# The prefix's keys and values formed in fp32 from the raw weights, four column-tiled products at a time

## The chip, the cores and the metric

The kernel runs on the 8 cores of one Trainium2 chip. Each core takes 16 of the 128 sequences and a copy of all weights; the cores exchange nothing. A core has TensorE (PE), VectorE (DVE), ScalarE (ACT), GpSimd (POOL) and SyncE (SP), each with its own in-order queue, joined by semaphores. The metric is the device time of the slowest core in microseconds.

## What is computed

A conditioning layer, an attention block with ten prefix tokens from an adapter, a LoRA product and a quantised feed-forward product. The part that the change touches is the prefix:

```
x = x + attn(cond(x, ...), w_attn, w_proj, adapter_wte, gating)
x = x + ffn(cond2(x, weight, adapter_ids), ...)

qkv  = einsum('btc,oc->bto', x, w_attn);            q, k, v  = split(qkv)     # 32 heads of 16
aqkv = einsum('btc,oc->bto', adapter_wte[None], w_attn); _, ak, av = split(aqkv)  # 10 prefix rows
y = softmax(rope(q) rope(k)^T / sqrt(16) + causal) v
y = y + gating * softmax(rope(q) ak^T / sqrt(512)) av
out = einsum('btc,oc->bto', y, w_proj)
```

`ak` and `av` are 10 x 512 each. They don't depend on the tokens.

## The kernel before

A core's 16 sequences of 32 tokens are four tiles (`TILES`) of 128 rows; the 512 channels are four chunks (`KC`) of 128. Each engine's program is written out by hand in the order in which it runs, and semaphores named in `names` join them (`done(engine, name, t)` waits for tile t).

**Loads.** SyncE issues all input loads on one queue, in the order of lines 220 to 234: the integers, the tiles of x (`load_x`) mixed with the four chunks of the attention weight (`load_wq`, 768 KB each, into `wq_raw`, which is a view of the tile `lora`), then the adapter's rows `ad` (512 rows of 10 numbers), the gate, the projection weight, the feed-forward weight and scales. `lora` later holds the fetched LoRA weights in five slots; the first three overlie `wq_raw`.

**Before tile 0's attention.** TensorE runs `hidden(0)`, `hidden(1)`, `condition(0)`, `hidden(2)`, `condition(1)`, `hidden(3)`, `condition(2)`, `condition(3)` (lines 464 to 471). `hidden(t)` makes the hidden layer, ScalarE applies gelu (`activate`), `condition(t)` makes the conditioned input. VectorE adds a bias (`a_out`), GpSimd masks it (`mask_a`), ScalarE and GpSimd split it in a high and a low part (`ath`, `atl`). ScalarE's program mixes this with `wq_high(c)`, which rounds a weight chunk to the high part as it lands; its first gelu stands behind `wq_high(0)`. VectorE makes the low part (`wq_low`). Every attention product is three products: high times high, high times low, low times high (`passes`).

**The prefix.** Behind `queries_keys(0)` (24 products) and `values(0)` (12), `prefix` (line 298) forms the prefix's keys (10 rows) and values (the ten rows repeated for eight heads, 80 rows) by 24 products of 512 columns from split copies of the adapter rows (`adrep`), which VectorE makes in `constants_on_chip` (lines 677 to 684). The keys are copied (`keep_prefix_keys`), turned (`turn_prefix_keys`) and placed by VectorE's `prefix` (line 703) into the block-diagonal tiles `akbd` and `avbd`.

**The rope and the keys of tile 0.** When queries and keys are done, VectorE rotates them (`rope`, lines 730 to 741), GpSimd adds the rotated part of the queries (line 897), TensorE turns both (`turn(0)`), ScalarE copies them to `qT` and `kT`. The keys are then spread by head into `kbd`: two parts by VectorE (line 746), one by ScalarE (547) and one by GpSimd (901); `keys_spread` counts the three. In GpSimd's queue the first three LoRA fetches (`fetch_lora`, line 914) stand between the rope and this part. `scores(0)` on TensorE starts with two mask products (line 332) and waits for the spread keys before the product of line 339. `prefix_scores(0)` (line 348) follows and waits for `adapter_ready`; then come `queries_keys(1)`, `attend(0)` and the rest. On VectorE `wp_low` (line 717) stands between `prefix` and the maxima of tile 0's scores (`shift`).

Of the kernel before, what the change touches and what calls it, by code (L numbers as in the profile page):

```python
# [8 lines left out]
F32 = mybir.dt.float32  # L9
# [35 lines left out]
def constants():  # L45
# [27 lines left out]
    put("channel", p[:, None] + P * np.arange(KC)[None, :])  # L73
    put("blk80", (p[:, None] // AD) == (np.arange(P)[None, :] // HD))
# [8 lines left out]
def build(nc, x, ints_d, w_sess, b_sess, w2, b2, w_qkv, w_proj, ad_t, gating, w_lora, w_ffn, bias, w_scale, in_scale, out_scale,  # L83
# [6 lines left out]
    with ExitStack() as es:  # L90
# [3 lines left out]
        B_Q, B_K, B_V, B_S, B_MIX, B_Y, B_Z = 0, 1, 2, 3, 5, 6, 7  # L94

# [49 lines left out]
        with ExitStack() as early:  # L145
            se = lambda name, shape, dt=F32: early.enter_context(nc.sbuf_tensor("s_" + name, shape, dt))
            g = [se("g_even", [P, 2, CH]), se("g_odd", [P, 2, CH])]
            am = [se("am_even", [P, KC, P]), se("am_odd", [P, KC, P])]
            wsess, wbd = se("wsess", [P, 2, HID]), se("wbd", [P, TILES, 2, HID])
            ad = se("ad", [P, KC, AD])  # L150
            adrep = [se("adrep_hi", [P, KC, HPC, AD], F32R), se("adrep_lo", [P, KC, HPC, AD], F32R)]
# [8 lines left out]
                 "at_high at_low hi_w lo_w wp_high wp_low wf_high wf_low ad_split adapter_done prefix_kept prefix_turned adapter_ready consts_ready scales_ready "  # L160
# [49 lines left out]
        def _(sp):  # L210
# [32 lines left out]
        def _(pe):  # L243
# [82 lines left out]
            def scores(t):  # L326
# [3 lines left out]
                pe.wait_ge(S["consts_ready"], 1)  # L330
                for k in range(GROUPS):
# [295 lines left out]
        def _(dve):  # L627
# [44 lines left out]
            def constants_on_chip():  # L672
# [4 lines left out]
                dve.wait_ge(ad_in, 16)  # L677
                src = ad[:, :, :].unsqueeze(2).broadcast_to([P, KC, HPC, AD])
                for c in range(KC):
                    m = dve.tensor_copy(adrep[0][:, c, :, :], src[:, c, :, :])  # L680
                link(m)
                for c in range(KC):
                    m = dve.tensor_tensor(adrep[1][:, c, :, :], src[:, c, :, :], adrep[0][:, c, :, :].bitcast(F32), ALU.subtract)
                m.then_inc(S["ad_split"], 1)
# [198 lines left out]
        def _(pool):  # L883
# [41 lines left out]
            pool.wait_ge(S["lo_w"], KC)  # L925
            for n in range(3):
# [57 lines left out]
```

## Time and profile before

| | us |
|---|---|
| median of 3 runs | 155.54 (153.67 to 156.15) |
| profiled execution, slowest core (2), span | 154.4 |
| TensorE busy | 136.2 (88%) |
| VectorE busy | 90.4 (59%) |
| ScalarE busy | 53.5 (35%) |
| GpSimd busy | 48.3 (31%) |
| spans of the eight cores | 146.2 to 154.4 |

The page gives for the profiled execution the span from the first to the last instruction of its slowest core; the runs give device times. The page's strip of 40 slices (3.86 us each) shows TensorE busy from start to end, with its granted clock at 5 to 9 tenths in a few slices; the transfer engines are busy in the first 30 us and then in four bursts of LoRA weights, one for each tile.

```profile
PE   6991996999959999799999999999999797974980
PEclk9999599999995699999999999999999999998699
DMA  4589999400099940006001999200499800994002
```

The row PE is the busy share of each slice in tenths, PEclk the clock that was granted to it, DMA the mean busy share of the sixteen transfer engines.

### The profile page before, as it was taken

To read this page: it belongs to the slowest core of one execution; us is meant where nothing else is said; L and a number is where in the kernel's file an instruction comes from. 1 tells how busy PE (TensorE), PEld (TensorE's weight loads), DVE (VectorE), ACT (ScalarE), POOL (GpSimd) and SP (SyncE) were. 2 spreads that over 40 slices of the span, in tenths; PEclk is the share of its full clock that TensorE was granted. 3 is DMA by queue.
4 is the path that set the end of the run, shared out by engine and by line. 5 is a ranking of instruction groups with operands and counts; after the bars stand their busy time and mean duration, and the time that the engine had idled before them with its cause. 6 is when DMAs were issued, how large, how long until landed. Compare 5 with 4: busy or idle time off the path is not lost.

```text
span 154.4 us, 2982 instructions; the slowest of 8 cores (146.2 to 154.4 us)
## 1 busy us (share of the span) xinstructions
PE 136.2 (88%) x1262; PEld 99.9 (65%) x1266; DVE 90.4 (59%) x161; ACT 53.5 (35%) x83; POOL 48.3 (31%) x44
## 2 busy tenths in 40 slices
PE   6991996999959999799999999999999797974980
PEld 2550855986548777768738977856886656863580
DVE  2433265899079868697784175877154984340264
ACT  0307539449280401832201391500177223130010
POOL 5000077882751014211048241017723008030000
PEclk9999599999995699999999999999999999998699
DMA  4589999400099940006001999200499800994002
GB/s 133 114 268 312 333 267 278 162 0 0 0 301 291 321 180 4 2 0 238 38 0 32 304 287 431 110 0 0 178 295 352 333 4 4 299 414 174 0 2 68
DMA packets 7373, 25.20 MB, mean 163 GB/s; under 512 B 2232, under 2 KB 2624, under 8 KB 5312
## 3 DMA queue, kind: packets, MB, share of 16 engines
q0 software_dynamic: 2304, 16.78, 30.9%
q1 hardware_dynamic: 4464, 7.94, 16.7%
q10 hardware_dynamic: 592, 0.30, 0.8%
q8 instruction: 10, 0.16, 0.4%
q14 instruction: 3, 0.02, 0.0%
HBM read 23.96 MB, written 1.05 MB: 162 GB/s over the span
## 4 chain that ended last, share of the span: by engine, by line
PE 65%; DMA 13%; DVE 6%; ACT 5%; issue 4%; POOL 3%; SPq 1%; DVEq 0%; POOLq 0%; ACTq 0%
PE ps L278 23%; PE ps L418 8%; DMA s_lora<-in_w_lora,s_lora_rows 7%; DMA s_lora<-in_w_qkv 6%; PE ps L395 6%; PE ps L444 5%; PE ps L268 4%; PE ps L339 3%; PE ps L348 3%; PE ps L323 2%; PE ps L367 2%; PE ps L307 2%; PE ps L305 2%; PE ps L381 2%; PE ps L377 2%
## 5 line engine op out<-in xcount | busy, mean ns | idle before, releaser
L278 PE MATMUL ps<-s_wq_hi,s_ath 128*128 128x512 f32 x48 | 20.2, 421 | 0.0
L278 PE MATMUL ps<-s_wq_hi,s_atl 128*128 128x512 f32 x48 | 19.5, 406 | 0.0
L278 PE MATMUL ps<-s_wq_lo,s_ath 128*128 128x512 f32 x48 | 19.4, 405 | 0.0
L914 POOL DMA_INDIRECT s_lora<-in_w_lora,s_lora_rows x16 | 15.4, 960 | 12.5 <-DVE s_wf_lo L721 4.8
L418 PE MATMUL ps<-s_lora,s_work 128*32 128x512 f32 (+1 forms) x160 | 16.3, 560 | 3.2 <-DMA s_lora<-in_w_lora,s_lora_rows 2.4
L418 PEld LDWEIGHTS ps<-s_lora,s_work 128*32 128x32 f32 x160 | 6.3, 123 | 11.2 <-issue 10.7
L906 POOL TENSOR_TENSOR s_pa<-s_pa,s_sma 128x320 f32<-128x320 f32 x4 | 3.0, 738 | 28.8 <-DVE s_sma L773 28.8
L688 DVE TENSOR_TENSOR s_wq_lo<-s_lora,s_wq_hi 128x1536 fp32r<-128x1536 f32 x4 | 7.7, 1936 | 6.9 <-ACT s_wq_hi L514 6.9
L560 ACT ACTIVATE s_paT<-ps 80x512 f32<-80x512 f32 x4 | 2.4, 594 | 25.2 <-PE ps L356 25.2
L278 PEld LDWEIGHTS ps<-s_wq_hi,s_atl 128*128 128x128 f32 x48 | 9.4, 197 | 2.2
L278 PEld LDWEIGHTS ps<-s_wq_hi,s_ath 128*128 128x128 f32 x48 | 9.6, 200 | 1.8
L278 PEld LDWEIGHTS ps<-s_wq_lo,s_ath 128*128 128x128 f32 x48 | 9.5, 198 | 1.9
L897 POOL TENSOR_TENSOR s_kbd<-s_kbd 128x512 f32<-128x512 f32 x4 | 7.2, 1794 | 10.7 <-DVE s_kbd L739 10.7
L534 ACT ACTIVATE s_vbd<-ps 32x512 f32<-32x512 f32 x16 | 9.7, 606 | 0.5 <-PE ps L278 0.4
L815 DVE SCALAR_TENSOR_TENSOR s_ql<-ps,s_qh 128x512 fp32r<-128x512 f32 (+1 forms) x5 | 2.9, 585 | 11.2 <-ACT s_qh L576 11.1
L268 PE MATMUL ps<-s_w2bd,s_g_even 128*128 128x128 f32 x32 | 5.4, 338 | 4.0 <-ACT s_g_even L523 4.0
L746 DVE TENSOR_SCALAR s_kbd<-s_kT,s_cst 128x512 f32<-128x512 f32 x8 | 7.0, 910 | 3.2 <-ACT s_kT L543 3.2
L887 POOL TENSOR_TENSOR s_am_even<-s_am_even,s_tmask 128x512 f32<-128x512 f32 x2 | 3.5, 1730 | 16.8 <-DVE s_am_even L695 16.8
L268 PEld LDWEIGHTS ps<-s_w2bd,s_g_even 128*128 128x128 f32 x32 | 4.9, 243 | 5.7 <-issue 4.0
L514 ACT ACTIVATE s_wq_hi<-s_lora 128x1536 fp32r<-128x1536 f32 x4 | 5.9, 1485 | 7.5 <-DMA s_lora<-in_w_qkv 7.5
L576 ACT ACTIVATE s_qh<-ps 128x512 fp32r<-128x512 f32 (+1 forms) x5 | 2.6, 512 | 14.9 <-PE ps L431 8.9
L901 POOL TENSOR_TENSOR s_kbd<-s_kT,s_cst 128x512 f32<-128x512 f32 x4 | 4.5, 1114 | 8.3 <-ACT s_kT L543 8.3
(146 smaller groups left out, 287.4 us busy)
## 6 DMA issues: line engine op xcount, KB each, us to landing
s_lora<-in_w_qkv SPq DMA_DIRECT2D x4, 768.0 KB, 12.6
s_x<-in_x SPq DMA_DIRECT2D x4, 256.0 KB, 9.3
s_lora<-in_w_proj SPq DMA_DIRECT2D x1, 1024.0 KB, 17.0
s_lora<-in_w_ffn SPq DMA_DIRECT2D x1, 1024.0 KB, 17.7
out_rows<-s_o_even SPq DMA_DIRECT2D x2, 256.0 KB, 3.3
s_ws<-in_w_scale SPq DMA_DIRECT2D x1, 256.0 KB, 9.0
s_bi<-in_bias SPq DMA_DIRECT2D x1, 256.0 KB, 8.8
s_lora<-in_w_lora,s_lora_rows POOLq DMA_INDIRECT x16, 8.9
```

The lines of the kernel that those rows point to most:

```text
L268: m = pe.matmul(ps[:, B_MIX + t % 2, chunk(c)], g[t % 2][:, j, chunk(c)], w2bd[:, HID * (1 - j):HID * (3 - j)], start=(j == 0), stop=(j == ...
L278: m = pe.matmul(ps[:, third, :], (ath, atl)[a][:, t, c, :], wq[b][:, c, third * CH:(third + 1) * CH], start=(c == 0 and n == 0), stop=(c = ...
L339: m = pe.matmul(ps[rows_of(b), B_S + k, chunk(c)], qT[half, c, rows_of(b)], kbd[half, :, c, rows_of(b)], start=False, stop=(c == KC - 1), ...
L395: m = pe.matmul(ps[:, PROJ[k], columns(t, k)], (yh, yl)[a][:, c, :], wp[b][:, c, columns(t, k)], start=(n == 0 and c == 0), stop=(n == 2 a ...
L418: m = pe.matmul(ps[rows_of(b), Y2[k], to], work[:, c * P + TOK * b:c * P + TOK * (b + 1)], lora[:, (BPT * t + b) % SLOTS, c * CH + to.star ...
L444: m = pe.matmul(ps[:, Z[k], to], (qh, ql)[a][:, c, :], wf[b][:, c, to], start=(n == 0 and c == 0), stop=(n == 2 and c == KC - 1), skip_gro ...
L514: act.activation(wq[0][:, c, :], wq_raw[:, c, :], ACT.Copy).then_inc(S["hi_w"], 1)
L534: m = act.activation(vbd[r, :, b, 0:HD], ps[r, B_V, :].rearrange("p (h d) -> p h d", d=HD), ACT.Copy)
L688: dve.tensor_tensor(wq[1][:, c, :], wq_raw[:, c, :], wq[0][:, c, :].bitcast(F32), ALU.subtract).then_inc(S["lo_w"], 1)
L746: m = dve.tensor_scalar(kbd[:, h, :, :], kT[:, :, :], const("head4")[:, h:h + 1], None, ALU.mult)
L897: pool.tensor_tensor(qk[:, 0, :], qk[:, 0, :], rot[:, 0, :], ALU.add).then_inc(S["rope_q"], 1)
L914: pool.indirect_dma_start(lora[:, n % SLOTS, :], None, lora_src, bass.IndirectOffsetOnAxis(ap=lora_rows[:, n:n + 1].bitcast(U32), axis=0)) ...
```

## The change

The prefix is no longer formed from the split copies behind `values(0)`. `prefix(c)` takes one weight chunk as it landed (`wq_raw`, fp32) and the adapter rows as they landed (`ad`, fp32), and issues four products of 10 rows by 256 columns: each goes to a column tile of its own (output partitions 0, 32, 64, 96), the first two are the two halves of the keys, the others of the values, all in one bank of PSUM. The four calls are spread among `hidden` and `condition`; `prefix(0)` waits for `ad_in`, and each `prefix(c)` for its chunk's landing. The load of `ad` moves ahead of the last two weight chunks in SyncE's queue. VectorE no longer makes `adrep`; it copies the four 10x256 results right behind `a_out(3)`. `turn_prefix` turns the keys by four transposes and repeats the values for the eight heads by two products with a constant matrix (`rep80`), before `turn(0)`; for its results it uses the banks of the scores and of `B_MIX`, so that `scores(0)` waits for `adapter_ready`, where `prefix_scores(0)` did. GpSimd's first fetches, which overwrite the raw weights, wait for `adapter_done` too. VectorE's `prefix` has two operations for the values where it had one. The constants grow by 80 columns.

```diff
+            sp.dma_start(ad[:, :, :], ad_t.rearrange("(c p) a -> p c a", p=P)).then_inc(ad_in, 16)
             load_wq(2)
             load_wq(3)
-            sp.dma_start(ad[:, :, :], ad_t.rearrange("(c p) a -> p c a", p=P)).then_inc(ad_in, 16)
...
-            def prefix():
-
-                pe.wait_ge(S["ad_split"], 1)
-                pe.wait_ge(S["hbias_ready"], 2)
-                done(pe, "a_out", TILES - 2)
-                for c in range(KC):
-                    for n, (a, b) in enumerate(passes):
-                        pe.matmul(ps[0:AD, B_MIX, :], adrep[a][:, c, 0, :], wq[b][:, c, CH:2 * CH], start=(c == 0 and n == 0),
-                                  stop=(c == KC - 1 and n == 2))
-                        m = pe.matmul(ps[0:HPC * AD, B_Z, :], adrep[a][:, c, :, :].rearrange("p h a -> p (h a)"),
-                                      wq[b][:, c, 2 * CH:3 * CH], start=(c == 0 and n == 0), stop=(c == KC - 1 and n == 2))
-                m.then_inc(S["adapter_done"], 1)
...
+            def prefix(c):
+
+                if c == 0:
+                    pe.wait_ge(ad_in, 16)
+                    pe.wait_ge(S["hbias_ready"], 2)
+                pe.wait_ge(wq_in[c], 16)
+                for n in range(4):
+                    m = pe.matmul(ps[TOK * n:TOK * n + AD, B_Z, 0:CH // 2], ad[:, c, :], wq_raw[:, c, CH + CH // 2 * n:CH + CH // 2 * (n + 1)],
+                                  start=(c == 0), stop=(c == KC - 1), skip_group_check=True)
+                if c == KC - 1:
+                    m.then_inc(S["adapter_done"], 1)
...
+                for c in range(KC):
+                    r = slice(TOK * (c // 2), TOK * (c // 2) + AD)
+                    pe.transpose(ps[:, B_AK[c // 2], AD * c:AD * (c + 1)], work[r, chunk(c % 2)], cst[r, r.start:r.stop])
+                for n, bank in enumerate(B_AV):
+                    r = slice(TOK * (n + 2), TOK * (n + 2) + AD)
+                    a, b = _layout["rep80"]
+                    m = pe.matmul(ps[0:HPC * AD, bank, 0:CH // 2], cst[r, a:b], work[r, 0:CH // 2], start=True, stop=True, skip_group_check=True)
...
                 pe.wait_ge(S["consts_ready"], 1)
+                pe.wait_ge(S["adapter_ready"], 1)
...
-                if t == 0:
-                    pe.wait_ge(S["adapter_ready"], 1)
...
             hidden(0)
             hidden(1)
+            prefix(0)
             condition(0)
             hidden(2)
+            prefix(1)
             condition(1)
             hidden(3)
+            prefix(2)
             condition(2)
+            prefix(3)
             condition(3)
             queries_keys(0)
             values(0)
-            prefix()
+            turn_prefix()
             turn(0)
-            turn_prefix_keys()
...
+                for n in range(4):
+                    r = slice(TOK * n, TOK * n + AD)
+                    m = dve.tensor_copy(work[r, 0:CH // 2], ps[r, B_Z, 0:CH // 2])
...
             a_out(3)
+            keep_prefix_keys()
             constants_on_chip()
             rope(0)
-            keep_prefix_keys()
             spread_keys(0)
             prefix()
...
             pool.wait_ge(S["lo_w"], KC)
+            pool.wait_ge(S["adapter_done"], 1)
```

How instructions stand in TensorE's queue at the start, before the change, from `hidden(0)` (s_x is x, s_wbd the weights of the hidden layer) to `condition(1)` (s_w2bd):

```order
L252 MATMUL ps<-s_x,s_wbd 128x512 [waits w_placed,x_in_1]
L252 MATMUL ps<-s_x,s_wbd 128x512
L268 MATMUL ps<-s_w2bd,s_g_even 128x128 [waits gelu_done,zeroed,w2_in]
L268 MATMUL ps<-s_w2bd,s_g_even 128x128 x7
L252 MATMUL ps<-s_x,s_wbd 128x512 [waits gelu_done,w_placed,x_in_2]
L252 MATMUL ps<-s_x,s_wbd 128x512
L268 MATMUL ps<-s_w2bd,s_g_odd 128x128 [waits gelu_done]
L268 MATMUL ps<-s_w2bd,s_g_odd 128x128 x7
```

And with the change (s_lora is the raw weight, s_ad the adapter rows):

```order
L253 MATMUL ps<-s_x,s_wbd 128x512 [waits w_placed,x_in_1]
L253 MATMUL ps<-s_x,s_wbd 128x512
L306 MATMUL ps<-s_lora,s_ad 10x256 [waits wq_in_0,hbias_ready,ad_in]
L306 MATMUL ps<-s_lora,s_ad 10x256 x3
L269 MATMUL ps<-s_w2bd,s_g_even 128x128 [waits gelu_done,zeroed,w2_in]
L269 MATMUL ps<-s_w2bd,s_g_even 128x128 x7
L253 MATMUL ps<-s_x,s_wbd 128x512 [waits gelu_done,w_placed,x_in_2]
L253 MATMUL ps<-s_x,s_wbd 128x512
L306 MATMUL ps<-s_lora,s_ad 10x256 [waits wq_in_1]
L306 MATMUL ps<-s_lora,s_ad 10x256 x3
```

Four products with a wait for the adapter rows now stand between `hidden(1)` and the first instruction of `condition(0)`.

TensorE's queue from the end of the 24 products to `scores(0)` before the change (s_kbd holds the rotated queries and keys there, s_work the prefix's keys, s_mask_b the mask):

```order
L305 MATMUL ps<-s_wq_hi,s_adrep_lo 10x512
L307 MATMUL ps<-s_wq_hi,s_adrep_lo 80x512
L323 MATMUL ps<-s_cst,s_kbd 128x128 [waits rope_q]
L323 MATMUL ps<-s_cst,s_kbd 128x128 x3
L323 MATMUL ps<-s_cst,s_kbd 128x128 [waits rope_k]
L323 MATMUL ps<-s_cst,s_kbd 128x128 x3
L315 MATMUL ps<-s_cst,s_work 128x10 [waits a_out,prefix_kept]
L315 MATMUL ps<-s_cst,s_work 128x10 x3
L332 MATMUL ps<-s_mask_b,s_ident_b 128x512 [waits consts_ready,q_kept]
L332 MATMUL ps<-s_mask_b,s_ident_b 128x512
L339 MATMUL ps<-s_kbd,s_qT 32x128 [waits keys_spread]
```

With the change:

```order
L317 MATMUL ps<-s_cst,s_work 128x10 [waits a_out,prefix_kept]
L317 MATMUL ps<-s_cst,s_work 128x10 x3
L321 MATMUL ps<-s_work,s_cst 80x256 x2
L329 MATMUL ps<-s_cst,s_kbd 128x128 [waits rope_q]
L329 MATMUL ps<-s_cst,s_kbd 128x128 x3
L329 MATMUL ps<-s_cst,s_kbd 128x128 [waits rope_k]
L329 MATMUL ps<-s_cst,s_kbd 128x128 x3
L339 MATMUL ps<-s_mask_b,s_ident_b 128x512 [waits adapter_ready,consts_ready,q_kept]
L339 MATMUL ps<-s_mask_b,s_ident_b 128x512
L346 MATMUL ps<-s_kbd,s_qT 32x128 [waits keys_spread]
```

The 24 products are gone, the turning of the prefix stands ahead of that of the queries, and the mask products wait for `adapter_ready`.

GpSimd's queue between the rope and the spread keys with the change; the order is that of before, and the wait for `adapter_done` is new:

```order
L902 TENSOR_TENSOR s_kbd<-s_kbd 128x512 [waits rope_parts]
L919 DMA s_lora<-in_w_lora,s_lora_rows 128x2048 [waits adapter_done,lo_w,rows_ready]
L919 DMA s_lora<-in_w_lora,s_lora_rows 128x2048 x2
L906 TENSOR_TENSOR s_kbd<-s_kT,s_cst 128x512 [waits k_kept]
```

The three fetches stand ahead of GpSimd's part of the spread keys.

## Rows read from the trace of the kernel before

**Rows 1.** Spans of the cores and the mean granted clock.

```profile
core 2: 154.4 us, clock 0.956
core 6: 151.8 us, clock 0.978
```

**Rows 2.** The chain of core 2: start, duration, what.

```profile
2.60 9.79 DMA s_lora<-in_w_qkv
...
28.80 8.20 PE ps L278 x36
...
42.33 0.23 PE ps L307
...
45.87 1.60 PE ps L339 x64
```

**Rows 3.** TensorE in order of time: start, duration, what, idle before and its releaser.

```profile
9.97 1.99 PE L252 MATMUL ps<-s_x,s_wbd 64*128 64x512 f32 x8
15.19 3.35 PE L268 MATMUL ps<-s_w2bd,s_g_even 128*128 128x128 f32 x16 [3.23 <-ACT s_g_even L523]
...
23.70 2.05 PE L268 MATMUL ps<-s_w2bd,s_g_even 128*128 128x128 f32 x16 [0.80 <-ACT s_g_even L523]
26.75 2.05 PE L268 MATMUL ps<-s_w2bd,s_g_odd 128*128 128x128 f32 x16 [0.99 <-ACT s_g_odd L523]
...
45.87 1.60 PE L339 MATMUL ps<-s_kbd,s_qT 64*32 64x128 f32 x64 [1.56 <-DVE s_kbd L746]
```

**Rows 4.** ScalarE in order of time, the high part of tile 0.

```profile
21.87 0.63 ACT L527 ACTIVATE s_ath<-s_am_even 128x512 fp32r<-128x512 f32 x1 [4.04 <-POOL s_am_even L887]
```

**Rows 5.** SyncE's issues in order of time, then each issue's us to landing.

```profile
5.20 1.56 SPq L215 DMA_DIRECT2D s_x<-in_x  x1
6.80 1.47 SPq L218 DMA_DIRECT2D s_lora<-in_w_qkv  x2
8.31 0.67 SPq L229 DMA_DIRECT2D s_ad<-in_ad_t  x1
...
s_x<-in_x SPq DMA_DIRECT2D x1, 256.0 KB, 11.8
...
s_lora<-in_w_qkv SPq DMA_DIRECT2D x1, 768.0 KB, 12.6
...
s_ad<-in_ad_t SPq DMA_DIRECT2D x1, 20.0 KB, 14.6
```

**Rows 6.** The chain of core 2 again, `adapt(0)`: 16 products, 512 columns each.

```profile
77.16 3.57 PE ps L418 x32
```

**Rows 7.** Stretches of cores 2, 6 and 2: busy by engine, clock, DMA share, GB/s.

```profile
15.60:19.00 3.40, 3.40 (x17) 3.15 (x17) 0.50 (x2) 2.08 (x3) 0.00 (x0) 0.50 0.98 339
...
15.50:22.20 6.70, 6.15 (x22) 4.46 (x23) 3.40 (x3) 2.93 (x4) 1.52 (x1) 0.50 0.95 288
...
46.40:53.20 6.80, 6.80 (x63) 5.55 (x50) 6.70 (x10) 1.24 (x3) 0.98 (x1) 0.50 0.98 312
```

**Rows 8.** VectorE in order of time.

```profile
33.09 0.52 DVE L680 CAST s_adrep_hi<-s_ad 128x80 fp32r<-128x80 f32 x4
...
35.26 1.28 DVE L737 TENSOR_TENSOR s_kbd<-ps,s_cst 128x512 f32<-128x512 f32 x2
...
42.60 0.68 DVE L701 COPY s_work<-ps 10x512 f32<-10x512 f32 x1 [4.20 <-PE ps L307]
44.15 1.67 DVE L746 TENSOR_SCALAR s_kbd<-s_kT,s_cst 128x512 f32<-128x512 f32 x2 [0.88 <-ACT s_kT L543]
...
46.99 2.28 DVE L717 TENSOR_TENSOR s_wp_lo<-s_lora,s_wp_hi 128x2048 fp32r<-128x2048 f32 x1
```

**Rows 9.** GpSimd in order of time: rope, two of three fetches, its key part.

```profile
37.75 1.81 POOL L897 TENSOR_TENSOR s_kbd<-s_kbd 128x512 f32<-128x512 f32 x1 [2.96 <-DVE s_kbd L739]
39.72 1.11 POOL L914 DMA_INDIRECT s_lora<-in_w_lora,s_lora_rows  x1 [0.17 <-issue]
...
42.39 0.94 POOL L914 DMA_INDIRECT s_lora<-in_w_lora,s_lora_rows  x1 [0.30 <-issue]
44.20 1.33 POOL L901 TENSOR_TENSOR s_kbd<-s_kT,s_cst 128x512 f32<-128x512 f32 x1 [0.88 <-ACT s_kT L543]
```

More of the change, by code:

```diff
@@ L38 @@
 for _name, _n in (("ident", P), ("causal", TOK), ("cos", 2 * HD), ("sin", 2 * HD), ("head8", HPC), ("head4", HPG), ("blk4", BPT),
-                  ("blk2", 2), ("tok", 1), ("part", 1), ("sess", 2), ("same_c", TOK), ("channel", KC), ("blk80", P)):
+                  ("blk2", 2), ("tok", 1), ("part", 1), ("sess", 2), ("same_c", TOK), ("channel", KC), ("blk80", P), ("rep80", HPC * AD)):
     _layout[_name] = (_at, _at + _n)
@@ L94, in build @@
         B_Q, B_K, B_V, B_S, B_MIX, B_Y, B_Z = 0, 1, 2, 3, 5, 6, 7
+        B_AK, B_AV = (B_Y, B_S), (B_Z, B_MIX)
         cst = sb("cst", [P, CST])
@@ L159, in build @@
         names = ("rows_ready tmask_ready onehot_ready selected w_chosen w_placed warm_ready zeroed v_zeroed ones_placed hbias_done hbias_ready h_done gelu_done a_done a_out a_masked "
-                 "at_high at_low hi_w lo_w wp_high wp_low wf_high wf_low ad_split adapter_done prefix_kept prefix_turned adapter_ready consts_ready scales_ready "
+                 "at_high at_low hi_w lo_w wp_high wp_low wf_high wf_low adapter_done prefix_kept prefix_turned adapter_ready consts_ready scales_ready "
                  "qk_done v_done rope_parts rope_q rope_k qt_done kt_done q_kept k_kept keys_spread v_kept s_done max_done sub_done "
@@ L296, in values, with turn_prefix @@
                 m.then_inc(S["v_done"], 1)
-            def prefix():
-                pe.wait_ge(S["ad_split"], 1)
-                pe.wait_ge(S["hbias_ready"], 2)
-                done(pe, "a_out", TILES - 2)
-                for c in range(KC):
-                    for n, (a, b) in enumerate(passes):
-                        pe.matmul(ps[0:AD, B_MIX, :], adrep[a][:, c, 0, :], wq[b][:, c, CH:2 * CH], start=(c == 0 and n == 0),
-                                  stop=(c == KC - 1 and n == 2))
-                        m = pe.matmul(ps[0:HPC * AD, B_Z, :], adrep[a][:, c, :, :].rearrange("p h a -> p (h a)"),
-                                      wq[b][:, c, 2 * CH:3 * CH], start=(c == 0 and n == 0), stop=(c == KC - 1 and n == 2))
-                m.then_inc(S["adapter_done"], 1)
-            def turn_prefix_keys():
+            def prefix(c):
[8 more added lines that the diff above has]
+                    m.then_inc(S["adapter_done"], 1)
+            def turn_prefix():
                 pe.wait_ge(S["prefix_kept"], 1)
@@ L676, in constants_on_chip @@
                 dve.tensor_copy(ident_b[:, :], ident).then_inc(S["consts_ready"], 1)
[L677 to L684, printed above, removed]
             def wq_low(c):
@@ L700, in keep_prefix_keys @@
                 dve.wait_ge(S["adapter_done"], 1)
-                dve.tensor_copy(work[0:AD, :], ps[0:AD, B_MIX, :]).then_inc(S["prefix_kept"], 1)
+                for n in range(4):
+                    r = slice(TOK * n, TOK * n + AD)
+                    m = dve.tensor_copy(work[r, 0:CH // 2], ps[r, B_Z, 0:CH // 2])
+                m.then_inc(S["prefix_kept"], 1)
             def prefix():
@@ L708, in prefix @@
                     dve.scalar_tensor_tensor(
-                        akbd[:, c, :].rearrange("p (h a) -> p h a", a=AD), ps[:, B_Y, AD * c:AD * (c + 1)].unsqueeze(1).broadcast_to([P, HPC, AD]),
+                        akbd[:, c, :].rearrange("p (h a) -> p h a", a=AD), ps[:, B_AK[c // 2], AD * c:AD * (c + 1)].unsqueeze(1).broadcast_to([P, HPC, AD]),
                         math.sqrt(HD) / math.sqrt(CH), bc(const("head8"), AD), ALU.mult, ALU.mult)
-                dve.scalar_tensor_tensor(avbd[:, :, :], ps[0:HPC * AD, B_Z, :].rearrange("p (c n) -> p c n", c=KC), gate[0:HPC * AD, 0:1],
-                                         const("blk80", HPC * AD).unsqueeze(1).broadcast_to([HPC * AD, KC, P]),
-                                         ALU.mult, ALU.mult).then_inc(S["adapter_ready"], 1)
+                for n, bank in enumerate(B_AV):
+                    m = dve.scalar_tensor_tensor(avbd[:, 2 * n:2 * n + 2, :], ps[0:HPC * AD, bank, 0:CH // 2].rearrange("p (c n) -> p c n", c=2),
+                                                 gate[0:HPC * AD, 0:1], const("blk80", HPC * AD).unsqueeze(1).broadcast_to([HPC * AD, 2, P]),
+                                                 ALU.mult, ALU.mult)
+                m.then_inc(S["adapter_ready"], 1)
             def wp_low():
```

3 lines of the change are left out of this document (1 added, 2 removed).

## The prediction

> **What bounds the kernel now.** I read the spans of the eight cores first [rows 1], because the time is that of the slowest core: core 2, span 154.4 us, with a low mean clock beside it. Core 6 follows at 151.8. Then I read the chain of core 2 [rows 2]. Its early part is a line of hand-overs: the first weight chunk lands at 12.4 us (2.60 + 9.79), ScalarE splits it and forms the first gelu, and only then can TensorE run `condition(0)` at 15.19. From 28.80 to 45.87 and beyond the chain stays on TensorE almost without a break: 36 full-width products in 8.20 us, then the 24 products of the prefix to 42.56 (42.33 + 0.23), then `turn(0)`, and a wait for the keys that ends at 45.87 when `scores(0)` starts. So two places matter: the start of `condition(0)`, and the stretch from the last product of `values(0)` (37.00) to `scores(0)`.
>
> The waits of TensorE [rows 3] show the slack at the start. TensorE is done with `hidden(0)` and `hidden(1)` at 11.96 and idle 3.23 us until `condition(0)`; before `condition(2)` and `condition(3)` it waits 0.80 and 0.99 us for gelu. ScalarE [rows 4] waits 4.04 us for the masked output of `condition(0)` and after that has no idle row until the gelu that `condition(3)` needs is made. A delay of `condition(0)` therefore reaches `queries_keys(0)` undiminished.
>
> **The start: what is added.** TensorE takes its instructions in order. `prefix(0)` now stands between `hidden(1)` and `condition(0)` and waits for the adapter rows, so their landing is the first term. In [rows 5] the fourth tile of x is issued at 5.20 and lands 11.8 later, at 17.0; the third weight chunk is issued at 6.80 and lands at 19.4; the adapter rows, last of all, at 8.31 + 14.6 = 22.9. The landings come in the order of issue, twelve microseconds after it, so the queue is full and a transfer's place in it decides when it lands. The new place is between the 17.0 and the 19.4. The rows are 20 KB; I take 17.3, with 17.0 and 19.4 as bounds. That is 2.1 us after `condition(0)` used to start.
>
> The DMA page of the Trainium skill (DMA: Bandwidth & Descriptors, Queues, rings and completion order) says that each of the sixteen engines takes the descriptors of a ring in order; the trace agrees, with landings at 17.0, 19.4 and 22.9 in the order of issue. If completion could overtake instead, the delay would be nothing and the case is the first rival.
>
> Then the four products of `prefix(0)`. No such product is in the trace; the nearest is `adapt`, 32 columns wide and 512 long, also four side by side, fp32: 3.57 us for 16 products [rows 6], 0.223 each, so 0.11 for 256 columns and 0.45 us for four. The other bound is that they don't overlap: `condition` takes 2.05 us for eight products of 128 columns [rows 3], 0.26 each, twice that for 256, about 2.05 us for the four. I take the low end, since form and data are those of `adapt`.
>
> TensorEngine Tiling (Array Packing) of the Trainium skill, Key Properties, holds against this that changing the tiling mode drains the engine. By that rule every `prefix(c)` pays two drains; the rows of `adapt` lie inside a stretch with both changes and show no gap, so I leave the sum as it is.
>
> Clock: on core 2 the granted clock was half from 15.6 to 19.0, after the idle 3.23 us, and `condition(0)` took 3.35 us in it where the same work takes 2.05 at full clock [rows 3, 7]. On core 6 the clock was half from 15.5 to 22.2. In the changed kernel TensorE is idle 5.3 us (11.96 to 17.3), 2.1 us more than it was, and the half clock should last as on core 6. I expect half clock through `prefix(0)` (0.9) and `condition(0)` (3.8, somewhat under twice 2.05): it ends at 17.3 + 0.9 + 3.8 = 22.0, and ended at 18.54 (15.19 + 3.35). Delay 3.45 us. At full clock it would be 17.3 + 0.45 + 2.05 = 19.8, delay 1.25. With the latest landing, 19.4, and the clock up again at about 22.2, some 4.7.
>
> `prefix(1)` stands behind `hidden(2)` with its chunk landed (it is issued ahead of the fourth tile of x, so by 17.0), and delays only `condition(1)`, whose consumer waits behind tile 0 on GpSimd. `prefix(2)` and `prefix(3)` (0.45 each) fit into the 0.80 and 0.99 us waits. They cost nothing; if the landing of chunk 3 (about 22.8, just ahead of the adapter rows' 22.9) slipped past the shifted 29, they would.
>
> **The middle: what is removed.** All times here are those of before, to be shifted by the delay. The 24 products go: 42.56 - 37.00 = 5.56 us of TensorE. But `turn(0)` needs the rotated queries, and then the rope is the bound. VectorE [rows 8] loses the eight operations on the adapter copies (33.09 to 35.26, 2.17 us) and gains four copies of 10x256 ahead of the constants, about 0.34 each by the pace of the 10x512 copy's 0.68 halved, 1.35 in sum. The rope starts 0.8 us sooner, at 34.45. GpSimd finished its addition at 39.56 (37.75 + 1.81) [rows 9]; now at 38.75. The `turn_prefix` products on TensorE (four transposes 0.4, two 256-long products, under 1.0) run from 37.0 to about 38.2, covered by this wait. So `turn(0)` starts at 38.8 against 42.5. VectorE's key spreading started at 44.15, released by ScalarE's copy of the turned keys; it can start 3.5 us sooner, at 40.65 (I leave 0.2 us to ScalarE's copies of the values, which end about then).
>
> That gain isn't kept whole. `scores(0)` needs three parts of the spread keys, one of them from GpSimd, and there the first three weight fetches stand ahead: they ran from 39.72 to 43.33 (42.39 + 0.94) and end now at 42.5. Before, they were over when the keys came at 44.20; now the keys come at 40.65 and wait. The GpSimd part then takes 1.04 to 1.33 us and ends near 43.8. On VectorE the keys (1.0 to 1.7) and `prefix` (about 1.35; 45.82 to 46.99 before, with one operation fewer) end near 43.4, and `scores(0)` now waits for that too, with 0.38 us of mask products behind it: 43.8 again. `scores(0)` starts at 43.9 to 44.0 against 45.87: gain 1.9 us. Bounds: 3.5, if the fetches are short, and nothing, if VectorE and GpSimd hold each other up over the now coinciding work (the two operations of VectorE took 1.67 us and GpSimd's 1.33 side by side; what they would take apart isn't in these rows).
>
> Behind `scores(0)`, VectorE was late as well: `wp_low` runs 46.99 to 49.27 and the maxima begin only then, though the scores were ready at 47.5. This moves 3.5 us earlier. On core 2 it wins nothing more, because TensorE is at half clock from 46.4 to 53.2 [rows 7] and itself the later one. On a core that keeps the clock there it would bring the gain to about 3.5; but TensorE is now nearly idle from 39.9 to 43.9, longer than the 1.56 us before `scores(0)` in [rows 3], and I expect most cores to run at half clock there, which takes up to 3.4 us back (6.8 us at half rate).
>
> **Sum on core 2.** Span 154.4 + 3.45 - 1.9 = 155.95, so +1.55. The median of the runs, 155.54, is 1.1 us above this span; the profile doesn't show what lies around it, and I carry the difference over: 155.54 + 1.5 = 157.0. Core 6, 2.6 us below core 2, would have to lose 2.6 us more than it to decide the time; its `condition(0)` ran at half clock already, so it loses less at the start.
>
> **Rivals.**
> *The adapter rows are there in time.* Then `prefix(0)` hides in the 3.23 us wait and only the middle counts: -1.9, or -3.6 where the clock stays up: 151.9 to 153.6. For it speaks that 20 KB are nothing beside a chunk; against it, the order of the landings. It decides if they land before about 14.7. Chance 0.1.
> *The clock is kept or regained at the start.* Delay 1.25 to 1.5, gain 1.9: 154.9 to 155.2. For it: on core 2 the half clock ended after 3.4 us. Against: it needs work in that stretch, and the work moved out of it. Chance 0.2.
> *The middle gains nothing (the other side).* The queue of GpSimd decides: three fetches and the key part behind them, in one line; if each fetch is held up by 0.6 us or more by VectorE's key spreading and `prefix`, `scores(0)` starts no sooner, and the start's 3.45 stays whole: 159.0. For it: the 1.67 and 1.33 us of the two engines side by side. Against: the fetches of before lasted 0.94 to 1.11 [rows 9]. Chance 0.2.
> *Forecast.* Half clock at the start, 1.9 us back in the middle. Chance 0.5, own range 155.8 to 158.4.
>
> **Numbers.** A measurement of this kernel tells about 2%, 3.1 us, from no change: below 152.4 is faster, above 158.65 slower. Faster needs the first rival with its full gain, 0.07. Slower is most of the third and a tail of the forecast with a late landing, 0.17. The rest, 0.76. The range leaves out the end of the first rival and the worst of the third: 153.9 to 159.2.
>
> **What would show it.** TensorE idle before the first product of `prefix(0)`, released by the adapter DMA, until 17 on core 2 (14.5 to 15.5 on cores whose tiles land sooner); `condition(0)` ending 2 to 3.5 us later; the clock at half there. Between `values(0)` and `turn(0)` under 1 us idle, waiting for GpSimd's addition. Before `scores(0)` an idle stretch of 3 us or more whose releaser is GpSimd's key part or VectorE's `avbd`. Three fetches directly ahead of the key part on GpSimd. The forecast is wrong if `condition(0)` starts by 15.5 on core 2, or if `scores(0)` starts less than 14.5 us (17.1 before, 15.2 by the sum) or more than 17 us after the first product of `queries_keys(0)`.

## The result and the profile after

The changed kernel takes 158.53 us (median of 4 runs, 157.28 to 159.01) against 155.14 us (4 runs, 153.67 to 156.15) before: 1.023 of the time, 95% interval 1.016 to 1.030. It is slower, by 3.4 us between the medians, where +1.5 was forecast; the interval excludes no change, but not a change under 2%. The time is inside the range of 153.9 to 159.2. In some executions the cores of one die show a lower clock and take longer; these are left out of the ratios. The profiled execution took 158.25 us, with spans of 146.5 to 156.1; the one before took 156.15 at a span of 154.4 [rows 1]. In this pair the difference is 2.1 us in time and 1.7 in span. The sum was made to a median of 155.54, that of the three runs known then.

The slowest core is now core 1. Its TensorE in order of time (start, duration, what, idle before and its releaser), to be laid beside [rows 3]:

```profile
11.28 1.99 PE L253 MATMUL ps<-s_x,s_wbd 64*128 64x512 f32 x8
17.14 0.89 PE L306 MATMUL ps<-s_lora,s_ad 128*10 128x256 f32 x8 [3.88 <-DMA s_ad<-in_ad_t]
17.96 3.38 PE L269 MATMUL ps<-s_w2bd,s_g_even 128*128 128x128 f32 x16
...
22.33 0.62 PE L306 MATMUL ps<-s_lora,s_ad 128*10 128x256 f32 x8
...
29.55 2.05 PE L269 MATMUL ps<-s_w2bd,s_g_odd 128*128 128x128 f32 x16 [0.44 <-ACT s_g_odd L531]
...
41.43 1.09 PE L329 MATMUL ps<-s_cst,s_kbd 128*128 128x128 f32 x8 [1.04 <-POOL s_kbd L902]
46.02 1.01 PE L339 MATMUL ps<-s_mask_b,s_ident_b 128*128 128x512 bf16 x2 [3.50 <-DVE s_avbd L715]
46.97 1.96 PE L346 MATMUL ps<-s_kbd,s_qT 64*32 64x128 f32 x64
...
58.27 1.15 PE L372 MATMUL ps<-s_vbd,s_pT 128*32 128x68 f32 x64
```

ScalarE's gelu that `condition(0)` needs, on the same core:

```profile
13.40 1.25 ACT L531 ACTIVATE s_g_even<-ps,s_hbias 128x512 f32<-128x512 f32 x2
```

Three things stand in them. TensorE stood 3.88 us for the adapter rows before `prefix(0)`, with `condition(0)` queued behind it. The gelu was done at 14.65 and `condition(0)` started at 17.96, so the rows and `prefix(0)` put it off by 3.3 us on this core. `turn(0)` now starts 1.04 us after the prefix's products, on GpSimd's addition. And TensorE idles 3.50 us before the mask products, where it idled 1.56 before `scores(0)`. The last row is the first product of `attend(0)`. Core 2 had it here before the change:

```profile
56.69 1.16 PE L367 MATMUL ps<-s_vbd,s_pT 128*32 128x68 f32 x64
```

Where the adapter rows landed follows from SyncE's timeline and each issue's us to landing: the fourth tile of x at 4.81 + 11.0 = 15.8, the adapter rows at 5.37 + 11.7 = 17.1 (compare [rows 5]).

```profile
4.81 0.52 SPq L216 DMA_DIRECT2D s_x<-in_x  x1
5.37 0.67 SPq L228 DMA_DIRECT2D s_ad<-in_ad_t  x1
```

```profile
s_x<-in_x SPq DMA_DIRECT2D x1, 256.0 KB, 11.0
...
s_ad<-in_ad_t SPq DMA_DIRECT2D x1, 20.0 KB, 11.7
```

The same core in stretches, beside [rows 7] (start:end, length, busy of TensorE, its weight loads, VectorE, ScalarE, GpSimd, then the granted clock, the DMA share, GB/s):

```profile
17.40:20.80 3.40, 3.40 (x21) 2.84 (x14) 0.00 (x0) 0.00 (x0) 0.00 (x0) 0.50 0.95 286
41.40:44.70 3.30, 1.09 (x8) 0.86 (x8) 1.21 (x4) 3.23 (x6) 2.62 (x3) 0.99 0.36 87
44.70:54.90 10.20, 8.88 (x84) 6.82 (x85) 8.79 (x15) 2.94 (x4) 2.64 (x3) 0.50 1.02 328
```

The last row is what the forecast lacked: half clock for 10.2 us, where core 2 had it for 6.8 before. The trace's clock records have a stretch at half clock around `scores(0)` on all eight cores (four of 10.2 us, two of 6.8, two of 3.4); before, on four (three of 6.8, one of 3.4).

VectorE, beside [rows 8]:

```profile
33.91 1.71 DVE L703 COPY s_work<-ps 10x256 f32<-10x256 f32 x4
35.65 0.29 DVE L682 COPY s_vbd<-s_cst 128x128 f32<-128x128 f32 x1
35.79 0.42 DVE L683 CAST s_mask_b<-s_cst 128x512 bf16<-128x512 f32 x1
...
37.11 1.29 DVE L742 TENSOR_TENSOR s_kbd<-ps,s_cst 128x512 f32<-128x512 f32 x2 [0.76 <-PE ps L279]
...
43.49 1.01 DVE L751 TENSOR_SCALAR s_kbd<-s_kT,s_cst 128x512 f32<-128x512 f32 x2 [3.24 <-ACT s_kT L551]
44.42 0.67 DVE L711 SCALAR_TENSOR_TENSOR s_akbd<-ps,s_cst 128x80 f32<-128x80 f32 x4
45.02 0.86 DVE L715 SCALAR_TENSOR_TENSOR s_avbd<-ps,s_gate,s_cst 80x256 f32<-80x256 f32 x2
```

The rope waits for its products here (0.76), so VectorE's saved work is used up. GpSimd, beside [rows 9], has the last fetch and its key part:

```profile
44.13 1.18 POOL L919 DMA_INDIRECT s_lora<-in_w_lora,s_lora_rows  x1 [0.27 <-issue]
45.34 1.05 POOL L906 TENSOR_TENSOR s_kbd<-s_kT,s_cst 128x512 f32<-128x512 f32 x1
```

The keys wait behind the fetches until 45.34 and are spread by 46.39; VectorE's `avbd` ends at 45.88 and the two mask products, at half clock, end near 47.0. So the mask products ended last, 0.6 us behind the keys.

### The profile page after: what moved, and what is told of

Same layout as the page of the kernel before. It is cut to its first block, busy times and chain, and to the rows that moved or that the text cites. A ratio compares the mean times of both kernels' runs of the same rounds, so it can differ in the third digit from the quotient of the medians.

```text
span 156.1 us, 3009 instructions; the slowest of 8 cores (146.5 to 156.1 us)
## 1 busy us (share of the span) xinstructions
PE 135.2 (87%) x1278; PEld 97.8 (63%) x1278; DVE 88.0 (56%) x157; ACT 53.3 (34%) x83; POOL 48.2 (31%) x44
## 4 chain that ended last, share of the span: by engine, by line
PE 48%; DMA 14%; another core or an unknown queue 9%; DVE 8%; ACT 8%; issue 4%; POOL 3%; SPq 3%; ACTq 0%; DVEq 0%; POOLq 0%
PE ps L279 15%; DMA s_ad<-in_ad_t 8%; DMA s_lora<-in_w_lora,s_lora_rows 7%; PE ps L423 6%; PE ps L400 6%; PE ps L449 5%; PE ps L346 4%; PE ps L269 3%; PE ps L353 2%; DVE s_mx L761 2%; PE ps L361 2%; POOL s_am_even L892 2%; ACT s_vbd L542 2%; PE ps L339 2%
## 5 line engine op out<-in xcount | busy, mean ns | idle before, releaser
L423 PE MATMUL ps<-s_lora,s_work 128*32 128x512 f32 (+1 forms) x160 | 16.3, 560 | 3.4 <-DMA s_lora<-in_w_lora,s_lora_rows 2.6
L919 POOL DMA_INDIRECT s_lora<-in_w_lora,s_lora_rows x16 | 15.6, 974 | 10.6 <-DVE s_wf_lo L726 4.8
L423 PEld LDWEIGHTS ps<-s_lora,s_work 128*32 128x32 f32 x160 | 6.3, 123 | 11.3 <-issue 11.0
L911 POOL TENSOR_TENSOR s_pa<-s_pa,s_sma 128x320 f32<-128x320 f32 x4 | 2.9, 737 | 29.8 <-DVE s_sma L778 29.8
L902 POOL TENSOR_TENSOR s_kbd<-s_kbd 128x512 f32<-128x512 f32 x4 | 7.1, 1783 | 10.8 <-DVE s_kbd L744 10.8
L751 DVE TENSOR_SCALAR s_kbd<-s_kT,s_cst 128x512 f32<-128x512 f32 x8 | 6.3, 827 | 5.6 <-ACT s_kT L551 5.6
L820 DVE SCALAR_TENSOR_TENSOR s_ql<-ps,s_qh 128x512 fp32r<-128x512 f32 (+1 forms) x5 | 2.9, 585 | 11.4 <-ACT s_qh L584 11.3
L584 ACT ACTIVATE s_qh<-ps 128x512 fp32r<-128x512 f32 (+1 forms) x5 | 2.6, 512 | 15.2 <-PE ps L436 9.0
L742 DVE TENSOR_TENSOR s_kbd<-ps,s_cst 128x512 f32<-128x512 f32 x8 | 5.2, 687 | 4.5 <-PE ps L279 4.5
L456 PE MATMUL ps<-s_warm 128*128 128x512 bf16 x14 | 6.1, 629 | 1.2 <-DVE s_warm L648 1.2
L761 DVE TENSOR_REDUCE s_mx<-ps 128x16 f32<-128x512 f32 x8 | 5.5, 686 | 2.7 <-PE ps L346 2.7
```

The costliest lines, as they stand in the source:

```text
L423: m = pe.matmul(ps[rows_of(b), Y2[k], to], work[:, c * P + TOK * b:c * P + TOK * (b + 1)], lora[:, (BPT * t + b) % SLOTS, c * CH + to.star ...
L751: m = dve.tensor_scalar(kbd[:, h, :, :], kT[:, :, :], const("head4")[:, h:h + 1], None, ALU.mult)
L761: dve.tensor_reduce(mx[:, k, :], s[k], AX.X, ALU.max).then_inc(S["max_done"], 1)
L902: pool.tensor_tensor(qk[:, 0, :], qk[:, 0, :], rot[:, 0, :], ALU.add).then_inc(S["rope_q"], 1)
L919: pool.indirect_dma_start(lora[:, n % SLOTS, :], None, lora_src, bass.IndirectOffsetOnAxis(ap=lora_rows[:, n:n + 1].bitcast(U32), axis=0)) ...
```

## Experiments

Four figures of the profiles serve as gauge, each over the eight cores: the start of `condition(0)`, the start of the first product of `queries_keys(0)` (median and latest core, us), and the distances from there to the first product of `scores(0)`, which differs by 0.13 us at most among the cores of a kernel, and to the first product of `attend(0)` (shortest and longest).

| kernel | condition(0) | queries_keys(0) | to scores(0) | to attend(0) | ratio to before |
|---|---|---|---|---|---|
| before | 13.7, 16.1 | 25.8, 29.8 | 17.3 | 25.1 to 28.2 | 1 |
| changed | 16.9, 18.2 | 29.9, 32.0 | 15.6 | 24.1 to 27.2 | 1.023 |
| changed, other chip | 17.1, 18.9 | 30.4, 32.7 | 15.6 | 24.4 to 27.2 | 1.020 |
| 1 rows issued early | 15.9, 18.4 | 28.6, 30.5 | 15.6 | 24.2 to 27.2 | 1.004 |
| 2 rows issued late | 21.4, 24.0 | 35.2, 37.5 | 15.6 | 24.1 to 26.9 | 1.050 |
| 3 warm in the middle | 17.0, 18.4 | 30.0, 31.5 | 15.2 | 22.8 to 22.9 | 0.999 |
| 4 keys first | 17.5, 18.7 | 31.2, 32.5 | 13.9 | 21.5 to 25.6 | about 1.017 |
| 5 before, wait alone | 16.3, 18.5 | 29.9, 30.7 | 17.3 | 25.1 to 28.3 | about 1.02 |
| 6 before, warm | 13.7, 17.6 | 25.7, 29.7 | 17.3 | 25.1 to 25.3 | 1.003 |
| 7 call moved | 15.4, 17.0 | 27.5, 30.9 | 15.6 | 24.1 to 27.2 | 0.988 |

The way to `attend(0)` goes with the length of the half clock on the core. Before the change it took 25.1 to 25.2 us on the four cores without one, 26.9 with 3.4 us of it and 28.1 to 28.2 with 6.8. In the changed kernel it took 24.1 to 24.5 us with 3.4 or 6.8 us of it, and 26.9 to 27.2 with 10.2.

**The changed kernel again**, beside runs 5, 6 and the sum of 1 and 3.

> The changed kernel itself, beside the others on one chip. All theories: 1.016 to 1.030 of the kernel before, as measured.

159.45 against 156.16: 1.020 (1.014 to 1.026). The result stands on a second chip.

**1. The rows issued early.**

```diff
             load_x(1)
+            sp.dma_start(ad[:, :, :], ad_t.rearrange("(c p) a -> p c a", p=P)).then_inc(ad_in, 16)
             load_wq(0)
```

> The changed kernel, with the load of the adapter rows issued ahead of the first weight chunk instead of behind the fourth tile of x. Theory A (the wait for these rows at the head of TensorE's queue moves the whole program): condition(0) starts where it did before the change (15.2 us on cores whose first chunk is late, 13 to 14 on the others), and the time falls by 2.5 to 3.5 us against the changed kernel's 158.5, to 155 to 156. Rival B (the wait at the start is absorbed later, and the loss comes from the half clock before and after scores(0) alone): 158 to 159.

1.004 (0.996 to 1.012). Most of the loss goes with the place of one load, so the wait isn't absorbed. But the start isn't as it was before. TensorE of the slowest core:

```profile
13.96 0.62 PE L306 MATMUL ps<-s_lora,s_ad 128*10 128x256 f32 x8 [1.65 <-DMA s_lora<-in_w_qkv]
16.63 3.40 PE L269 MATMUL ps<-s_w2bd,s_g_even 128*128 128x128 f32 x16 [2.05 <-ACT s_g_even L531]
```

`prefix(0)` waits for the weight chunk now, and ScalarE's rounding of that chunk, on which gelu and `condition(0)` hang, starts at 13.0 us in the median of the cores, against 11.8 in the changed kernel. Whether the rows ahead of the chunk are the reason isn't shown: with this order the medians are 13.0 here, 12.6 with 1 and 3 together and 11.5 in run 9, and 10.8 to 12.0 in the kernels without it.

**2. The rows issued late**, behind the last chunk as before the change.

```diff
-            sp.dma_start(ad[:, :, :], ad_t.rearrange("(c p) a -> p c a", p=P)).then_inc(ad_in, 16)
             load_wq(2)
             load_wq(3)
+            sp.dma_start(ad[:, :, :], ad_t.rearrange("(c p) a -> p c a", p=P)).then_inc(ad_in, 16)
```

> The changed kernel, with the load of the adapter rows put back behind the last weight chunk, where it was before the change: they land near 20 to 23 us instead of 15.2 to 17.2. Theory A: every us of later landing is a us of time, so 158.5 + 4.5 to 5.5 = 163 to 164. Rival B (the start is absorbed): under 160.

1.050 (1.038 to 1.061), 164.4 us.

```profile
10.77 1.99 PE L253 MATMUL ps<-s_x,s_wbd 64*128 64x512 f32 x8
23.06 1.04 PE L306 MATMUL ps<-s_lora,s_ad 128*10 128x256 f32 x8 [10.30 <-DMA s_ad<-in_ad_t]
24.03 3.40 PE L269 MATMUL ps<-s_w2bd,s_g_even 128*128 128x128 f32 x16
```

`queries_keys(0)` starts 5.5 us later on the latest core than in the changed kernel (37.5 against 32.0), and the ratio is up by 2.7%, 4.2 us. Most of the delay reaches the end.

**3. The clock kept up in the middle.**

```diff
             turn(0)
+            for n in range(15):
+                pe.matmul(ps[:, B_S + 1, :], warm[:, 0:P], warm[:, :], start=True, stop=True)
```

> The changed kernel, with 15 bf16 products of a zeroed tile (about 0.22 us each, 3.2 us) on an unused bank behind turn(0), where TensorE sat idle 3.5 us. Theory C (the longer idle time before scores(0) costs the clock, and this gives back what the middle gained): granted clock full from 41 to 55 us, queries_keys(1) 5.5 instead of 7.5 us on the slowest core, time down by 2 to 3.5 us to 155 to 156.5. Rival: the clock there matters little, since VectorE bounds attend(0) anyway: 158 to 159.

0.999 (0.991 to 1.007): 2.3% below the changed kernel, or 2.1% by the changed kernel's ratio on the other chip. The slowest core's TensorE, then two stretches of it:

```profile
40.77 3.40 PE L486 MATMUL ps<-s_warm 128*128 128x512 bf16 x15
44.47 0.59 PE L339 MATMUL ps<-s_mask_b,s_ident_b 128*128 128x512 bf16 x2 [0.30 <-DVE s_avbd L717]
44.99 1.16 PE L346 MATMUL ps<-s_kbd,s_qT 64*32 64x128 f32 x64
46.08 1.12 PE L353 MATMUL ps<-s_akbd,s_qT 128*128 128x80 f32 x8
```

```profile
41.00:44.50 3.50, 3.20 (x16) 1.32 (x15) 2.60 (x9) 3.39 (x4) 2.86 (x4) 1.00 0.33 103
44.50:55.00 10.50, 10.31 (x169) 8.20 (x170) 9.91 (x14) 1.98 (x4) 2.05 (x3) 1.00 1.01 264
```

The clock is full here, and on all eight cores from 23 us until past 130. The scores take 1.16 us instead of 1.96, and the way to `attend(0)` is 22.8 to 22.9 us on every core. The products do no work of the kernel and write to a bank that is free then, so what they bring back is the price of the clock.

**4. The keys first.**

```diff
             rope(0)
-            spread_keys(0)
             prefix()
+            spread_keys(0)
...
+            spread_keys(0)
             for n in range(3):
                 fetch_lora(n)
-            spread_keys(0)
```

> The changed kernel, with GpSimd's part of the spread keys ahead of its three first fetches, and VectorE's prefix ahead of its own part of the spread keys (in the 3 us in which it waited for the keys). Theory A: scores(0) starts about 14 us after the first product of queries_keys(0) instead of 15.6, TensorE's idle time before it shrinks from 3.5 to about 1.5 us, and the time falls by 1.5 to 3 us, to 155.5 to 157. Rival (the middle isn't what bounds): 158 to 159.

`scores(0)` starts 13.9 us after the first product, 1.8 sooner, as expected. The time doesn't follow: 158.3 and 159.7 us, about 1.017 of the 156.4 before on that chip, where 155.5 to 157 was expected. Two times don't tell this from the changed kernel. Two things stood against the gain in the profiled execution. Seven of its eight cores have half clock in the middle, the slowest from 42.9 to 53.1; and `queries_keys(0)` starts 1.3 us later in the median than in the changed kernel, though nothing ahead of it was changed. How much either took isn't shown. The key parts of the slowest core are side by side once more:

```profile
43.41 1.66 DVE L751 TENSOR_SCALAR s_kbd<-s_kT,s_cst 128x512 f32<-128x512 f32 x2 [1.51 <-ACT s_kT L551]
43.55 1.25 POOL L906 TENSOR_TENSOR s_kbd<-s_kT,s_cst 128x512 f32<-128x512 f32 x1 [2.25 <-ACT s_kT L551]
```

Side by side with GpSimd's the two operations of VectorE take 1.66 us, beside the fetches they took 1.01.

**5. The kernel before, with the wait alone.**

```diff
+            sp.dma_start(ad[:, :, :], ad_t.rearrange("(c p) a -> p c a", p=P)).then_inc(ad_in, 16)
             load_wq(2)
             load_wq(3)
-            sp.dma_start(ad[:, :, :], ad_t.rearrange("(c p) a -> p c a", p=P)).then_inc(ad_in, 16)
...
             hidden(1)
+            pe.wait_ge(ad_in, 16)
             condition(0)
```

> The kernel before the change, with nothing but the moved load of the adapter rows and a wait for them ahead of condition(0). Theory A: the wait alone makes it 1.5 to 3.5 us slower, 1.01 to 1.023, with condition(0) on slow cores at 17 to 18 and the rest of the program shifted by as much. Rival B (absorbed): 1.00.

158.8 and 159.3 us against 156.0, about 1.02. This kernel has all 24 products and none of the change but the load's place and the wait, and it is about as slow as the changed one (159.45 beside it). The load's place isn't the cause by itself: run 7 keeps it, without this wait, and is faster.

```profile
10.59 1.99 PE L252 MATMUL ps<-s_x,s_wbd 64*128 64x512 f32 x8
...
16.77 3.62 PE L268 MATMUL ps<-s_w2bd,s_g_even 128*128 128x128 f32 x16 [4.20 <-DMA s_ad<-in_ad_t]
```

**6. The kernel before, warm in the middle**: 7 products in its wait before `scores(0)`.

```diff
             turn_prefix_keys()
+            for n in range(7):
+                pe.matmul(ps[:, B_S + 1, :], warm[:, 0:P], warm[:, :], start=True, stop=True)
```

> The kernel before the change, with 7 warm products (1.5 us) in the 1.56 us in which TensorE waits for the spread keys. Theory C (the half clock around scores(0) costs only where TensorE bounds, and before the change VectorE's low part of the projection weight bounded on cores with full clock): gain under 1.5 us, 0.99 to 1.0. Rival (the clock is worth as much here as in the changed kernel, 3.7 us): 0.975 to 0.98.

1.003 (0.999 to 1.008), with no half clock between 20 and 130 us on any core. Before the change the clock there was worth nothing in the time; in the changed kernel it was worth 2.3%. In part this fits the gauges: before, four cores kept the clock anyway, and on one of them (core 3) the scores were done at 44.5 while the maxima started at 46.7, behind `wp_low` on VectorE; `attend(0)` waited for VectorE. But on the three cores with 6.8 us of half clock the way to `attend(0)` took 28.1 to 28.2 us, and here it takes 25.1 to 25.3 on all. Why nothing of these 3 us reaches the time isn't shown. From `attend(0)` to the end the cores of before take 93.0 to 98.8 us, which can hide it.

**1 and 3 together.**

> The changed kernel with both remedies: adapter rows issued ahead of the first weight chunk, and 15 warm products behind turn(0). Theory A+C (two separate losses, about 3.0 us from the late start and 3.7 us from the half clock around scores(0)): they add up, 5.5 to 7 us below the changed kernel, 0.975 to 0.99 of the kernel before. Rival (each alone already removed the larger part of one common loss, since the long idle time at the start and that before scores(0) hand the half clock on): no more than 4 us below, 0.995 to 1.005.

0.978 (0.968 to 0.988, from two times). The two gains against the changed kernel, 1.8% and 2.3%, add up to the 4.2% measured. They are two losses, not one: the rival's 0.995 lies outside the interval.

**7. One call moved.**

```diff
             hidden(1)
-            prefix(0)
             condition(0)
             hidden(2)
+            prefix(0)
             prefix(1)
```

> The changed kernel with one call moved: prefix(0) behind condition(0) and hidden(2), the load of the adapter rows where the change put it. Theory A (head of the queue): condition(0) no longer waits for the rows, and what now waits, prefix(0), has 2 us of slack behind it, so this is as good as loading them earlier: 1.000 to 1.008 of before. If the rows' landing itself mattered at that place: 1.02.

0.988 (0.982 to 0.994), better than expected and than run 1. The load stays behind the fourth tile, so no chunk is held up, and what waits for it is not ahead of `condition(0)`:

```profile
15.62 3.75 PE L269 MATMUL ps<-s_w2bd,s_g_even 128*128 128x128 f32 x16 [3.52 <-ACT s_g_even L531]
19.30 2.08 PE L253 MATMUL ps<-s_x,s_wbd 64*128 64x512 f32 x4
21.31 1.17 PE L306 MATMUL ps<-s_lora,s_ad 128*10 128x256 f32 x16
```

The wait is gone from the slowest core's rows. Against the changed kernel this one line is worth 3.2 to 3.5%, more than the 2% of the wait in run 5. Its half clock in the middle is that of the changed kernel (3.4 to 10.2 us on all eight cores); why it is faster than run 1 isn't shown.

**8. Warm at the start too.** Run 3 with 20 more such products between `hidden(1)` and `prefix(0)`.

> The changed kernel, with 15 warm products behind turn(0) and 20 more (4.3 us) between hidden(1) and the wait for the adapter rows. If the half clock at the start is a cost of its own: condition(0) takes 2.05 us on every core, prefix(0) 0.55, and the time falls another 1 to 2 us below the kernel with the 15 products alone (0.999 of before), to 0.985 to 0.993. Rival (the wait for the rows is all of the start's loss, and the slow cores' clock was half there before the change too): 0.995 to 1.003.

0.998 (0.993 to 1.002) against 0.999 for run 3. `condition(0)` takes 2.05 us on every core, as at full clock, yet the time isn't told apart from run 3's. On two cores the filling products themselves ran beyond 19 us and held `prefix(0)` up, so whether the half clock at the start costs anything stays open.

**9 and 10. Everything together.** Run 9: the rows early, the keys first, 3 warm products behind `turn(0)` and 5 behind the masks. Run 10: the same with the call moved instead of the load.

> Adapter rows issued early, GpSimd's key part ahead of its fetches, VectorE's prefix ahead of its key part, 3 warm products behind turn(0) and 5 between the mask products and the first product of scores(0). If the fetches ahead of the key part bound the middle: scores(0) starts 13.8 us after the first product of queries_keys(0), at full clock, and the time is 1 to 1.5 us below the kernel with early rows and 15 warm products, 0.965 to 0.975 of before. Rival (the engines' key parts side by side take the gain back): as that kernel, 0.975 to 0.985.

> The changed kernel with prefix(0) behind hidden(2), load as the change has it, and the middle of the kernel that was fastest so far (GpSimd's key part ahead of its fetches, VectorE's prefix ahead of its key part, 3 and 5 warm products). If moving the call is worth more than the earlier load (0.988 against 1.004 of before, alone), this comes out below that kernel's 0.973, at 0.955 to 0.970. If the two only differ by chance, 0.970 to 0.980.

Run 9 is the fastest kernel: 151.75 us, 0.973 (0.967 to 0.980) of before, with `scores(0)` at 13.9 us and full clock in the middle. Run 10 is 0.982 (0.970 to 0.994, from three times), and the two aren't told apart. So 1 and 7 differ alone (1.004 and 0.988) and not in this company. In run 9 the wait ahead of `scores(0)` is for VectorE's key part and no longer passes through the mask products; on four cores the 64 scores products take longer, with gaps for which the trace names no releaser:

```profile
39.68 0.92 PE L348 MATMUL ps<-s_kbd,s_qT 64*32 64x128 f32 x46 [0.50 <-DVE s_kbd L755]
40.83 0.42 PE L348 MATMUL ps<-s_kbd,s_qT 64*32 64x128 f32 x5 [0.23 <-issue]
41.60 0.50 PE L348 MATMUL ps<-s_kbd,s_qT 64*32 64x128 f32 x13 [0.35 <-issue]
```

They take 2.4 us instead of 1.2, and the way to `attend(0)` is 22.7 us on these four cores and 21.5 on the others. The cause is open.

## Why the prediction was right, and where it was off

*The landing decides.* Right. The rows landed at 17.1 (forecast 17.3, on another core), directly behind the fourth tile, and run 2 moved the time with them. The Trainium skill (DMA: Bandwidth & Descriptors, Queues, rings and completion order) says that each transfer engine consumes the descriptors of a ring in order; the trace agrees, with landings at 15.8 and 17.1 in the order of issue. The first rival, rows there in time, fell.

*The delay of condition(0), 3.45 us.* Right in kind. On core 1 the rows and `prefix(0)` cost 3.3 us. `queries_keys(0)` starts 2.8 us later on the slowest core of the one profile than on that of the other (31.36 and 28.56), 4.1 in the median of the cores and 2.2 on the latest. Not all of it is of the change: the first weight chunk was rounded 0.9 us later in the median (11.8 against 10.9). Run 5 priced the wait alone at about 3 us of the kernel's time.

*prefix(0).* It took 0.89 us in the row of core 1 (forecast 0.9). At full clock the row has 0.62 with its tail, and 0.55 to the next start, against 0.45. The four products do run side by side. The Trainium skill (TensorEngine Tiling (Array Packing), Key Properties) says that changing the tiling mode drains TensorE; the trace leaves 0.1 us at most for it, what is missing between 0.45 and 0.55. `prefix(2)` and `prefix(3)` fitted into the waits.

*The middle, 1.9 us.* `scores(0)` came 1.7 us nearer to the first product (17.3 to 15.6). The prediction let two paths end together, GpSimd's part behind the fetches and VectorE's `prefix` with the mask products behind it. The second ended last, since the two mask products took 1.01 us at half clock instead of the 0.38 that was counted, and the four copies on VectorE 1.71, not 1.35. VectorE's constants were sooner done, 0.29 and 0.42 us for operations that had taken 0.77 and 1.29, but the rope then waited for TensorE. The two paths lay 0.6 us apart, and only taking both away (run 4) gave the next 1.8 us.

*The step that failed* is the clock's term in the sum on core 2. It was put at nothing more, since core 2 was at half clock from 46.4 to 53.2 already. It was 10.2 us instead of 6.8, and it came on every core, four of which had not paid before. From the chain, on core 1 after the change, scores, prefix scores and `queries_keys(1)` took 1.89 + 1.93 + 7.49 = 11.3 us; on core 2 before, 1.60 + 1.92 + 7.37 = 10.9; at full clock, on core 2 of run 3, 7.7. The way to `attend(0)` has it whole. At full clock the change is worth 2.3 us there (25.1 to 22.8), where the prediction had about 3.5 for such a core; a half clock of 10.2 us takes 4.0 of it back, where it had up to 3.4. So a core that kept the clock before loses 1.8 us in the middle. The prediction said that most cores would lose the clock, but didn't let that into a time which is a maximum over eight. Run 3 measured the whole term: 2.3% of the time, about 3.6 us. In the time of the kernel the middle then brings nothing of the 1.9 forecast, since the changed kernel is no faster than the kernel before with the wait alone (run 5).

*Luck in the number.* On the slowest cores of the two profiles the misses cancel. The start costs 2.8 us and not 3.45; the way to `attend(0)` is 1.2 us shorter (28.13 to 26.91) and not 1.9; the rest is equal within 0.1; together +1.7 in span where +1.55 was forecast. Between the medians it is 3.4. That time, 158.53, lies in the stated range, but outside the forecast's own 155.8 to 158.4, and nearer to the 159.0 of the rival for slower than to 157.0.

*The middle gains nothing* was that rival. It came true in the time, but not by its mechanism: with the clock kept, the middle's gain is there (run 3 against run 5, 0.999 against about 1.02, and 22.9 against at least 25.1 us to `attend(0)`); without it, half clock takes it back.

## What to carry to other kernels

Before work is put into a gap of an in-order engine, ask for every input when it lands, by its place in the load queue, and put the instruction behind those of the engine that are on the chain: here one call moved behind two others was worth 3%. A saving that turns busy TensorE time into a wait must be priced at the clock that the wait leaves behind, on all cores, since the slowest one is timed; filling the wait with products that do no work tells what the clock costs.

## What was not expected of the hardware

The half clock in the middle lasted 10.2 us on four of eight cores, although TensorE was busy for 8.9 us of the 10.2 on core 1; what it had done before was 1.1 us of work in 3.3. Filling the wait ahead of it kept the full clock on all eight cores and was worth 2.3% of the time, while in the kernel before the same filling shortened the way to `attend(0)` by 3 us on three cores and brought nothing.
